# The first products of seven experts as seven products of quarters, with the differences of rows and weights formed on GpSimd

## The chip, the cores and the metric

One core of a Trainium2 chip runs the whole kernel. The metric is the device time of one execution in microseconds (us), the median of the runs. The core has five engines with queues of their own: TensorE (PE, matrix products), VectorE (DVE), ScalarE (ACT), GpSimd (POOL) and SyncE (SP, which here issues DMA transfers). GpSimd also issues the indirect transfers, which gather and scatter rows.

## The reference

The kernel computes a block of cross attention and then a mixture of experts, on 4 batches of 2048 tokens of width 512. The change lies in the experts. Of each of 8 experts the 1024 tokens with the largest weights are taken, and every one goes through two linear layers:

```python
x = x + xattn(layernorm(x), ctx)
...
vals, idx = jax.lax.top_k(caw.T, expert_capacity)          # 1024 tokens for each of 8 experts
tokens = x_flat[index].reshape(E, expert_capacity, hidden)  # 8 x 1024 x 512
inter = jax.nn.relu(jnp.einsum('ech,eih->eci', tokens, first_linear))   # 1024 x 512 by 512 x 1024
out = jnp.einsum('eci,ehi->ech', inter, second_linear)                  # 1024 x 1024 by 1024 x 512
out = out * vals[:, :, None]
final = jnp.zeros((n_tokens, hidden)).at[index].add(out)
```

All of it is float32. The kernel forms a float32 product from halves in float16: a value is written as high part plus low part, and of the four products of the parts three are summed (high by high, high by low, low by high).

## The kernel before

The kernel has one program for each engine, written out by hand. The order of the instructions in a program is the order in which its engine runs them, and semaphores hold an instruction until others are done. No planner is at work; what stands first in the code of an engine blocks what stands behind it.

The attention fills the first half of the time. From about 745 us the experts run one after the other. For expert e:

- **Tokens.** GpSimd gathers eight blocks of 128 token rows (`gather_x`, L581). ScalarE normalises a block (`norm_row`, L822) and copies it to float16, the high part (L836); VectorE forms the low part (L1729); SyncE issues a transposing DMA of both parts, 1024 columns (`x_T`, L412), into `xT`, from which the first products read. For expert 0 alone the transposes are products on TensorE.
- **Weights.** SyncE loads W1 and W2, 2 MB each (`load_w`, L404), into `stage1` and `stage2`. VectorE takes the maximum of each row of the weights in four pieces (L1678, L1682), GpSimd the maximum over the partitions (`weight_max`, L574, an all-reduce), VectorE makes a power of two of it (`weight_scale`, L1705 to L1710), and with this scale ScalarE writes the high part (`w_hi`, L817) and VectorE the low part (`w_lo`, L1717), in four pieces. The halves `w1s` and `w2s` exist twice, for even and odd experts.
- **First products** (`ffn1`, L1193): 16 groups, 12 matmuls each (4 slices of the 512 columns times three products of parts). A group makes 128 of the 1024 inner columns for 512 tokens. ScalarE applies relu and makes the high part (`h_hi`, L845), VectorE the low part (`h_lo`, L1753).
- **Second products** (`ffn2`, L1207): 8 blocks of 128 tokens, 24 matmuls each. VectorE multiplies a block by the gate and adds the rows that GpSimd gathered from the output (`gather_o`, L590; `y_row`, L1763), and GpSimd scatters the sum back (L595).

While expert e runs its second products, the tokens and W1 of e+1 are prepared; W2 of e+1 is converted during the first products of e+1. GpSimd's order in one expert is: eight gathers of tokens, eight gathers of output rows, the all-reduce for W1, eight scatters, the all-reduce for W2.

The attention uses GpSimd for additions too (`q_lo` L524, L530, L544, L550), and early for two all-reduces (`all_max`, L569). In the lists of instructions below an `ISA` row with names is an all-reduce. An `ISA` row without names stands where the program goes over from all-reduces to other operations of GpSimd or back.

## Time and profile before

| | |
|---|---|
| time, median of 3 runs | 1432.09 us (1432.07 to 1432.61) |
| the profiled execution | 1432.1 us |
| its span, first to last instruction | 1430.3 us |
| TensorE busy | 1305.6 us, 91% of the span |
| VectorE, ScalarE, GpSimd busy | 67%, 56%, 51% |
| mean granted clock of TensorE | 0.969 of full speed |

The engines work side by side, so the shares do not add up to 100%. The times of single instructions come from the one profiled execution. "Idle before" in a row is how long the engine stood still before the instruction, and the name behind the arrow is what released it; "issue" stands for time in which it waited for nothing that the profile shows. The second half of the kernel, the experts, is seen best in a timeline of TensorE and in the busy times of windows that are one block of products long.

### The profile page before, as it was taken

Reading aid. Unit: us, or ns where it says so; the run is one execution under the profiler, and the core shown is the slowest. Engines: PE = TensorE matmul, PEld = TensorE weight load, DVE = VectorE, ACT = ScalarE, POOL = GpSimd, SP = SyncE. Lnnn points to the kernel's source line nnn. Section 1 sums busy time; section 2 is a strip of 40 time slices with the busy share of each in tenths; the row PEclk is TensorE's granted clock in tenths of the full one; section 3 lists DMA queues with packets and bytes.
Section 4 is the critical chain, followed back from the end, with each engine's and each line's share of the span. In section 5 each row is a group of like instructions: output and inputs, shape, how many; then the busy total and the mean of one; then the engine's idle time right before and its main releaser. Section 6 shows DMA issues by size and latency. Waiting matters only on the chain.

```text
span 1430.3 us, 30524 instructions
## 1 busy us (share of the span) xinstructions
PE 1305.6 (91%) x12267; PEld 774.8 (54%) x12330; DVE 954.9 (67%) x1808; ACT 806.1 (56%) x1272; POOL 732.5 (51%) x781
## 2 busy tenths in 40 slices
PE   6648999989998999996749999999999999999996
PEld 3436777767676777774536444444444444444442
DVE  8779898989888787888765545454554545355421
ACT  4668888878997899997365415143341513334210
POOL 3378878877877778777323242232414133241301
PEclk9979999999998999998959999999999999999998
DMA  6158899978886687779443574556446465644401
GB/s 198 54 119 215 202 244 218 219 183 213 200 213 183 156 192 186 172 215 218 122 139 87 158 185 139 152 169 155 142 125 195 132 158 161 161 139 127 101 18 41
DMA packets 319574, 228.88 MB, mean 160 GB/s; under 512 B 253305, under 2 KB 253689, under 8 KB 319434
## 3 DMA queue, kind: packets, MB, share of 16 engines
q1 hardware_dynamic: 304074, 176.28, 49.4%
q0 software_dynamic: 15360, 50.66, 11.9%
q8 instruction: 97, 1.59, 0.4%
q14 instruction: 43, 0.35, 0.1%
HBM read 118.98 MB, written 50.86 MB: 119 GB/s over the span
## 4 chain that ended last, share of the span: by engine, by line
PE 74%; DVE 10%; POOL 6%; issue 3%; SPq 2%; ACT 2%; DMA 1%; DVEq 0%; POOLq 0%; ACTq 0%
PE ps L1207 23%; PE ps L1193 23%; PE ps L1093 9%; PE ps L1023 7%; PE ps L1074 3%; PE ps L1110 2%; PE ps L1007 2%; POOL sd L544 2%; SPq L391 1%; DVE sm L1458 1%; PE ps L1046 1%; DVE x L1480 1%; PE ps L996 1%; POOL oT L530 1%; POOL ph L550 1%
## 5 line engine op out<-in xcount | busy, mean ns | idle before, releaser
L1193 PE MATMUL ps<-xT,w1s 128*128 128x512 f16 (+1 forms) x1632 | 336.4, 369 | 1.9 <-DVE xT L1723 1.5
L1207 PE MATMUL ps<-w2s,hT 128*128 128x512 f16 x1536 | 332.8, 379 | 0.0
L845 ACT ACTIVATE hT<-ps 128x512 f16<-128x512 f32 (+1 forms) x136 | 77.8, 572 | 355.9 <-PE ps L1193 355.9
L1193 PEld LDWEIGHTS ps<-xT,w1s 128*128 128x128 f16 x1632 | 160.8, 99 | 175.3 <-issue 1.9
L1207 PEld LDWEIGHTS ps<-w2s,hT 128*128 128x128 f16 x1536 | 150.2, 98 | 181.3
L595 POOL DMA_INDIRECT out_dram<-ys,idx x64 | 71.8, 1122 | 278.3 <-DVE ys L1763 278.3
L1023 PE MATMUL ps<-xnT,wqh 128*128 128x256 f16 x1536 | 193.8, 277 | 7.6 <-ACT partq L733 7.6
L1093 PE MATMUL ps<-woh,oT 128*128 128x512 f16 x768 | 181.1, 384 | 10.7 <-POOL oT L530 4.8
L1753 DVE SCALAR_TENSOR_TENSOR hT<-ps,hT 128x512 f16<-128x512 f32 (+1 forms) x136 | 88.6, 658 | 138.4 <-ACT hT L845 138.3
L1763 DVE SCALAR_TENSOR_TENSOR ys<-ps,gs,og 128x512 f32<-128x512 f32 x64 | 48.1, 751 | 189.8 <-PE ps L1207 189.8
L550 POOL TENSOR_TENSOR ph<-sd,ph 128x1232 f16<-128x1232 f32 x64 | 162.3, 2536 | 18.7 <-ACT ph L756 18.1
L1023 PEld LDWEIGHTS ps<-xnT,wqh 128*128 128x128 f16 x1536 | 151.4, 100 | 29.8 <-ACT partq L733 5.9
L544 POOL TENSOR_TENSOR sd<-sd,rr 128x1232 f32<-128x1232 f32 x64 | 144.0, 2251 | 5.3
L1093 PEld LDWEIGHTS ps<-woh,oT 128*128 128x128 f16 x768 | 75.2, 99 | 93.6 <-POOL oT L530 8.9
L1074 PE MATMUL ps<-pT,vb 128*32 128x256 f16 (+1 forms) x2400 | 88.8, 282 | 22.3 <-DMA vb<-vsh 13.1
L524 POOL TENSOR_TENSOR qT<-partq,qT 128x256 f16<-128x256 f32 x128 | 87.3, 683 | 34.6 <-ACT partq L733 27.1
L1441 DVE SCALAR_TENSOR_TENSOR sd<-ps,lim,mx 128x1232 f32<-128x1232 f32 x64 | 96.0, 1500 | 6.5
L1458 DVE TENSOR_REDUCE sm<-sd 128x8 f32<-128x616 f32 x128 | 99.5, 783 | 0.0
L1429 DVE TENSOR_REDUCE ps<-ps 128x16 f32<-128x1232 f32 x64 | 91.2, 1424 | 7.4 <-PE ps L1046 7.4
L1480 DVE SCALAR_TENSOR_TENSOR x<-ps,scr,xr 128x512 f32<-128x512 f32 x64 | 48.0, 749 | 64.1 <-PE ps L1093 63.9
L581 POOL DMA_INDIRECT xg<-xrow_dram,gix x64 | 65.7, 1027 | 48.6 <-issue 48.6
L756 ACT CAST ph<-sd 128x1232 f16<-128x1232 f32 x64 | 77.8, 1215 | 22.1 <-POOL sd L544 22.1
(206 smaller groups left out, 1977.4 us busy)
## 6 DMA issues: line engine op xcount, KB each, us to landing
xr<-x SPq DMA_DIRECT2D x64, 256.0 KB, 3.4
xrow_dram<-x SPq DMA_DIRECT2D x64, 256.0 KB, 3.7
out_dram<-x SPq DMA_DIRECT2D x64, 256.0 KB, 4.2
stage<-w1T SPq DMA_DIRECT2D x8, 2048.0 KB, 9.6
stage<-w2T SPq DMA_DIRECT2D x8, 2048.0 KB, 8.4
xt<-x SPq DMA_DIRECT2D x59, 256.0 KB, 3.2
xs<-x SPq DMA_DIRECT2D x56, 256.0 KB, 4.1
wqf<-wq SPq DMA_DIRECT2D x1, 1024.0 KB, 7.3
```

Of the source, the lines that this page charges most:

```text
L524: pool.tensor_tensor(qT[:, G % 2, 1, g, :], partq[:, g % 2, :], qT[:, G % 2, 0, g, :], ALU.subtract).then_inc(S["qlo"], 1)
L544: pool.tensor_tensor(heads(t), heads(t), rr[:, t % 2, :].unsqueeze(2).to_broadcast([P, HEADS, NKV]), ALU.mult).then_inc(S["pn"], 1)
L550: pool.tensor_tensor(ph[:, t % 2, 1, 0:KALL], sd[:, t % SDB, :], ph[:, t % 2, 0, 0:KALL], ALU.subtract).then_inc(S["plo"], 1)
L1023: ins = pe.matmul(bA[n][:, 0:GW], wqh[:, b, k, g * P:(g + 1) * P], xnT[:, G % 2, 4 * a + k, :], start=(k == 0 and i == 0), stop=(k == 3 an ...
L1074: ins = pe.matmul(bA[n][strip, cols], vb[0:K, b, a, k, strip], pT[0:K, G % 2, d, c, :], start=(i == begins[j]), stop=(i == ends[j]), tile_ ...
L1093: ins = pe.matmul(bA[0][:, :], oT[:, G % 2, a, g, j * P:(j + 1) * P], woh[:, b, g, :], start=False, stop=(g == 3 and i == 2))
L1193: ins = pe.matmul(hb[z][:, 0:wide], w1s[e % 2][:, a, k, ic * P:(ic + 1) * P], xT[:, 4 * b + k, cols], start=(k == 0 and i == 0), stop=(k = ...
L1207: ins = pe.matmul(yb[z][:, :], hT[:, a, k, s * P:(s + 1) * P], w2s[e % 2][:, b, k, :], start=(k == 0 and i == 0), stop=(k == 7 and i == 2))
L1429: dve.tensor_reduce(four(raw), scores, AX_X, ALU.max).then_inc(S["raw"], 1)
L1441: dve.scalar_tensor_tensor(sd[:, t % SDB, :].rearrange("p (g j k) -> p g j k", g=4, j=4), scores, lim[:, 2:3], four(mx[:, t % 2, :]).unsqu ...
L1458: dve.tensor_reduce(sm[:, t % 2, hs], heads(t)[:, hs, :], AX_X, ALU.add).then_inc(S["sm"], 1)
L1753: dve.scalar_tensor_tensor(hT[:, 1, ic, cols], hb[(f - 1) % 4][:, 0:count * P], 0.0, hT[:, 0, ic, cols], ALU.max, ALU.subtract).then_inc(S ...
```

## The change

For experts 1 to 7 the first products are formed by the Strassen-Winograd scheme. W1 and the tokens are cut into quarters; seven products of quarters or of sums of quarters give the four quarters of the result. Each of the seven is formed in four parts (j = 0 to 3) of 128 inner columns, with 6 matmuls, so an expert has 28 such products, 168 matmuls instead of 192. They run in the order of the table `PRODUCTS`, as pairs (p, j). Expert 0 is left as it was. What comes with this:

- **Rows.** For a pair p of token blocks (p and p+4) ScalarE and VectorE halve the raw rows (`raw_hi`, `raw_lo`), SyncE transposes 1536 columns (`raw_T`), GpSimd forms four differences of 256 columns in place (`row_sums`, L678 to L684), these are halved (`sums_hi`, `sums_lo`) and transposed, 2048 columns (`sums_T`).
- **Weights.** GpSimd forms four sums of quarters of W1, 1024 columns each, in place (`weight_sum`, L695 to L701); seven left quarters are halved (`left_hi` on ScalarE, `left_lo` on VectorE). The converted weights `w1s` and `w2s` exist once, not twice; so W2 of an expert is converted during its own first products, once the second products of the preceding one are over.
- **Results.** ScalarE copies products 1, 6 and 7 out of the accumulators (`part_out`, 12 an expert), VectorE adds to these copies (`sum_up`, 12), and relu and halving follow (`sum_hi`, `last_hi`, `sum_lo`).
- **Order on GpSimd.** Gathers of tokens, four gathers of output rows, all-reduce for W1, sixteen row differences, then four times a scatter, a gather of output rows and a sum of weights, then four scatters and the all-reduce for W2.

```python
```diff
+PRODUCTS = ((1, 0), (2, 0), (5, 0), (6, 0), (1, 1), (7, 0),
+            (2, 1), (6, 1), (3, 0), (4, 0), (5, 1), (7, 1),
+            (1, 2), (2, 2), (3, 1), (6, 2), (4, 1), (5, 2), (7, 2),
+            (1, 3), (2, 3), (3, 2), (6, 3), (4, 2), (7, 3), (5, 3), (4, 3), (3, 3))
+CONVERTED = (1, 2, 4, 5, 7, 6, 3)
...
-        w1s = [sb("w1s0", [P, 2, 4, I], F16), None]
+        w1s = sb("w1s", [P, 2, 4, I], F16)
...
-            def x_T(e, s):
-                z = s % 4
-                sp.wait_ge(S["xlo"], 8 * e + s + 1)
-                if s == 0:
-                    sp.wait_ge(S["f1"], f1_count(e - 1, 15))
-                sp.dma_start_transpose(xT[:, :, s * P:(s + 1) * P], xh[:, z, :]).then_inc(S[f"xT{z}"], 16)
+            def raw_T(e, p):
+                z = p % 2
+                sp.wait_ge(S["xlo"], 8 + 2 * (4 * (e - 1) + p + 1))
+                if p == 0 and e == 1:
+                    sp.wait_ge(S["f1"], f1_count(0, 15))
+                elif p == 0:
+                    sp.wait_ge(S["prod"], m_count(e - 1, 3, 3))
+                sp.dma_start_transpose(xS[:, 0:12, p * P:(p + 1) * P], xh[z][:, 0:1536]).then_inc(S[f"xT{z}"], 16)
+            def sums_T(e, p):
+                z = p % 2
+                sp.wait_ge(S["tlo"], 4 * (e - 1) + p + 1)
+                sp.dma_start_transpose(xS[:, 12:28, p * P:(p + 1) * P],
+                                       xh[z][:, 1536:3584]).then_inc(S[f"xT{2 + z}"], 16)
...
-            for e in range(E):
+            for e in range(1, E):
+                load_w(e, 2)
+                raw_T(e, 0)
+                raw_T(e, 1)
+                sums_T(e, 0)
+                raw_T(e, 2)
+                sums_T(e, 1)
+                raw_T(e, 3)
+                sums_T(e, 2)
+                sums_T(e, 3)
                 if e + 1 < E:
-                    load_w(e + 1, 2)
-                for s in range(8):
-                    if e + 1 < E:
-                        x_T(e + 1, s)
-                    if s == 5 and e + 2 < E:
-                        load_w(e + 2, 1)
+                    load_w(e + 1, 1)
...
+            def row_sums(e, p):
+                q = 4 * (e - 1) + p
+                b11, b21 = xg[:, p, 0:256], xg[:, p, 256:512]
+                b12, b22 = xg[:, p + 4, 0:256], xg[:, p + 4, 256:512]
+                pool.wait_ge(S["xlo"], 8 + 2 * (q + 1))
+                pool.tensor_tensor(b11, b12, b11, ALU.subtract).then_inc(S["tsum"], 1)
+                pool.wait_ge(S["tsum"], 4 * q + 1)
+                pool.tensor_tensor(b12, b22, b12, ALU.subtract).then_inc(S["tsum"], 1)
+                pool.wait_ge(S["tsum"], 4 * q + 2)
+                pool.tensor_tensor(b22, b22, b11, ALU.subtract).then_inc(S["tsum"], 1)
+                pool.wait_ge(S["tsum"], 4 * q + 3)
+                pool.tensor_tensor(b21, b21, b22, ALU.subtract).then_inc(S["tsum"], 1)
+            def weight_sum(e, n):
+                k = 4 * (e - 1) + n
+                a11, a12, a21, a22 = left[1], left[2], left[7], left[4]
+                if n == 0:
+                    pool.wait_ge(S["w1lo"], w1_count(e, 3))
+                else:
+                    pool.wait_ge(S["wsum"], k)
+                if n == 0:
+                    ins = pool.tensor_tensor(a22, a21, a22, ALU.add)
+                elif n == 1:
+                    ins = pool.tensor_tensor(a21, a11, a21, ALU.subtract)
+                elif n == 2:
+                    ins = pool.tensor_tensor(a11, a22, a11, ALU.subtract)
+                else:
+                    ins = pool.tensor_tensor(a12, a12, a11, ALU.subtract)
+                ins.then_inc(S["wsum"], 1)
...
             weight_max(0, 2)
-            for s in range(8):
-                gather_o(0, s)
             for e in range(E):
                 if e + 1 < E:
-                    for s in range(8):
+                    for s in (0, 4, 1, 5, 2, 6, 3, 7):
                         gather_x(e + 1, s)
-                if e:
-                    for s in range(8):
-                        gather_o(e, s)
+                for s in range(4):
+                    gather_o(e, s)
                 if e + 1 < E:
                     weight_max(e + 1, 1)
+                    for p in range(4):
+                        row_sums(e + 1, p)
                 for s in range(8):
                     scatter(e, s)
+                    if s < 4:
+                        gather_o(e, s + 4)
+                    if e + 1 < E and s < 4:
+                        weight_sum(e + 1, s)
                 if e + 1 < E:
                     weight_max(e + 1, 2)
...
+            def left_hi(e, n):
+                p, c = CONVERTED[n], w_scale(e, 1)
+                if n == 0 and e == 1:
+                    act.wait_ge(S["f1"], f1_count(0, 15))
+                elif n == 0:
+                    act.wait_ge(S["prod"], m_count(e - 1, 3, 3))
+                if n == 0:
+                    act.wait_ge(S["w1s"], e + 1)
+                if n >= 3:
+                    act.wait_ge(S["wsum"], 4 * (e - 1) + n - 2)
+                act.activation(left_s[p][:, 0], left[p], ACT.Copy, scale=scr[:, 40 + c:41 + c]).then_inc(S["w1hi"], 1)
...
+                for n, (p, j) in enumerate(PRODUCTS):
+                    if sum_of(n - 2):
+                        sum_hi(e, *sum_of(n - 2))
+                    if p in (1, 6, 7):
+                        part_out(e, p, j)
+                    if p == 4:
+                        last_hi(e, j)
+                    if p == 6:
+                        w_hi(e, 2, j)
+                    if e + 1 < E and (p, j) == (5, 2):
+                        norm_row(e + 1, 0)
+                    if e + 1 < E and (p, j) == (3, 2):
+                        norm_row(e + 1, 4)
+                    if e + 1 < E and (p, j) == (5, 3):
+                        raw_hi(e + 1, 0)
...
+            def product(e, p, j):
+                bank = hb[{2: 2, 3: 3, 5: 3}.get(p, j % 2)]
+                if p == 1 and j == 0:
+                    pe.wait_ge(S["w1lo"], w1_count(e, 3))
+                    pe.wait_ge(S["xT0"], 32 * e)
+                    pe.wait_ge(S["xT1"], 32 * e)
+                if p == 5 and j == 0:
+                    pe.wait_ge(S["w1lo"], w1_count(e))
+                    pe.wait_ge(S["xT2"], 32 * e)
+                    pe.wait_ge(S["xT3"], 32 * e)
+                if p == 1 and j >= 2:
+                    pe.wait_ge(S["hlo"], h_count(e, 21, j - 2))
+                if p == 2 and j:
+                    pe.wait_ge(S["sum"], c_count(e, 11, j - 1))
+                if p == 5 and j:
+                    pe.wait_ge(S["sum"], c_count(e, 12, j - 1))
+                if p == 6:
+                    pe.wait_ge(S["part"], u_count(e, 1, j))
+                if p == 7:
+                    pe.wait_ge(S["part"], u_count(e, 6, j))
+                if p == 4:
+                    pe.wait_ge(S["part"], u_count(e, 7, j))
+                if p == 3:
+                    pe.wait_ge(S["sum"], c_count(e, 22, j))
+                fresh = p in (1, 2, 5)
+                for c in range(2):
+                    for i, (a, b) in enumerate(((0, 0), (0, 1), (1, 0))):
+                        ins = pe.matmul(bank[:, :], left_s[p][:, a, c, j * P:(j + 1) * P], xS[:, right_s[p][b] + c, :],
+                                        start=(fresh and c == 0 and i == 0), stop=(c == 1 and i == 2), skip_group_check=True)
+                ins.then_inc(S["prod"], 1)
...
+                weight_scale(e, 1)
+                if e == 1:
+                    raw_lo(1, 0)
+                raw_lo(e, 1)
+                sums_lo(e, 0)
+                raw_lo(e, 2)
+                y_row(e - 1, 0)
+                sums_lo(e, 1)
+                raw_lo(e, 3)
+                for n in range(3):
+                    left_lo(e, n)
+                y_row(e - 1, 1)
+                sums_lo(e, 2)
+                sums_lo(e, 3)
+                y_row(e - 1, 2)
+                weights = weight_max(e, 2)
+                steps(weights, 2)
+                left_lo(e, 3)
+                y_row(e - 1, 3)
+                steps(weights, 1)
+                left_lo(e, 4)
+                y_row(e - 1, 4)
+                steps(weights, 9)
+                left_lo(e, 5)
+                y_row(e - 1, 5)
+                left_lo(e, 6)
+                y_row(e - 1, 6)
+                gates(e)
+                y_row(e - 1, 7)
+                weights = weight_max(e + 1, 1) if e + 1 < E else iter(())
+                for n, (p, j) in enumerate(PRODUCTS):
+                    if n and PRODUCTS[n - 1][0] == 4:
+                        sum_lo(e, 21, PRODUCTS[n - 1][1])
+                    if sum_of(n):
+                        sum_up(e, *sum_of(n))
+                    if sum_of(n - 2):
+                        sum_lo(e, *sum_of(n - 2))
+                    if n == 1:
                         weight_scale(e, 2)
                         gate_scale(e)
-                    if n in (5, 7, 9, 11):
-                        w_lo(e, 2, (n - 5) // 2)
-                    if n == 14 and e + 1 < E:
-                        steps(weight_max(e + 1, 1), 9)
-                for s in range(8):
-                    if e + 1 < E:
-                        turn_x(e + 1, s)
-                        if s == 7:
-                            gates(e + 1)
-                    y_row(e, s)
-                    if e + 1 < E:
-                        if s == 0:
-                            weight_scale(e + 1, 1)
-                        if 1 <= s < 5:
-                            w_lo(e + 1, 1, s - 1)
-                        if s == 7:
-                            steps(weight_max(e + 1, 2), 9)
+                    if (p, j) in ((6, 1), (1, 2), (6, 2), (1, 3)):
+                        steps(weights, 1)
+                    if (p, j) == (6, 3):
+                        steps(weights, 9)
+                    if e + 1 < E and (p, j) == (4, 3):
+                        raw_lo(e + 1, 0)
+                    if p == 7:
+                        w_lo(e, 2, j)
+                sum_lo(e, 12, 3)
```
```

Three places in the lists of instructions show what is moved. First GpSimd, from the scatters of one expert to the all-reduce for W1 of the next but one, before (`scr` holds maxima, `xg` token rows, `og` output rows):

```order
L595 DMA out_dram<-ys,idx 8192x512 x8
L574 ISA scr<-scr 128x1
L581 DMA xg<-xrow_dram,gix 128x528 x8
L590 DMA og<-out_dram,gix 128x512 x8
L574 ISA scr<-scr 128x1
```

The same place now, from the third scatter round of an expert on (`stage_139` is W1's buffer):

```order
L706 DMA out_dram<-ys,idx 8192x512
L669 DMA og<-out_dram,gix 128x512
L701 TENSOR_TENSOR stage_139<-stage_139 128x2x512
L706 DMA out_dram<-ys,idx 8192x512 x4
L649 ISA
L649 ISA scr<-scr 128x1
L658 DMA xg<-xrow_dram,gix 128x528 x8
L669 DMA og<-out_dram,gix 128x512 x4
L649 ISA scr<-scr 128x1
L678 ISA
L678 TENSOR_TENSOR xg<-xg 128x256
L680 TENSOR_TENSOR xg<-xg 128x256
```

The all-reduce for W2 now stands behind the sums of weights and the scatters, with an ISA row without names ahead of it, and another such row stands ahead of the row differences.

Second VectorE, around the scale of W2, which is the TENSOR_SCALAR to RECIPROCAL on `scr`; before:

```order
L1763 SCALAR_TENSOR_TENSOR ys<-ps,gs,og 128x512
L1678 TENSOR_REDUCE amx<-stage_140 128x1 x4
L1682 TENSOR_REDUCE scr<-amx 128x1
L1753 SCALAR_TENSOR_TENSOR hT<-ps,hT 128x512 x4
L1705 TENSOR_SCALAR scr<-scr 128x1
L1707 TENSOR_SCALAR scr<-scr 128x1
L1709 COPY scr<-scr 128x1
L1710 RECIPROCAL scr<-scr 128x1
```

And now (`wq_142` holds left quarters, `running` the copies of products, `stage_141` is W2's buffer):

```order
L1950 SCALAR_TENSOR_TENSOR wq_142<-stage_139,scr,wq_142 128x1024
L2013 SCALAR_TENSOR_TENSOR ys<-ps,gs,og 128x512
L1987 COPY gate<-xg 128x8
L2013 SCALAR_TENSOR_TENSOR ys<-ps,gs,og 128x512
L1974 TENSOR_TENSOR running<-ps,running 128x512
L1926 TENSOR_SCALAR scr<-scr 128x1
L1928 TENSOR_SCALAR scr<-scr 128x1
L1930 COPY scr<-scr 128x1
L1931 RECIPROCAL scr<-scr 128x1
L1994 TENSOR_SCALAR gs<-gate,scr 128x8
L1979 SCALAR_TENSOR_TENSOR hT<-running,hT 128x512
L1974 TENSOR_TENSOR running<-ps,running 128x512
```

W2's scale stood behind four groups of the first products; it now stands behind the first sum of products, the last two rows of the preceding expert are written just ahead of it, and the low part of the inner values and the next sums are queued behind it.

Third ScalarE at the start of an expert's products, now (`w2s` is the first quarter of W2's high part):

```order
L954 ACTIVATE wq_142<-stage_139,scr 128x1024 x3
L982 COPY running<-ps 128x512
L988 ACTIVATE hT<-running 128x512
L982 COPY running<-ps 128x512
L931 ACTIVATE w2s<-stage_141,scr 128x1024
L982 COPY running<-ps 128x512 x2
```

The last two rows are those of products (1,1) and (7,0); the quarter of W2 stands ahead of them.

## Rows read from the trace of the kernel before

**Rows 1.** The page: busy times with shares; the chain that ended last, by engine.

```profile
PE 1305.6 (91%) x12267; PEld 774.8 (54%) x12330; DVE 954.9 (67%) x1808; ACT 806.1 (56%) x1272; POOL 732.5 (51%) x781
...
PE 74%; DVE 10%; POOL 6%; issue 3%; SPq 2%; ACT 2%; DMA 1%; DVEq 0%; POOLq 0%; ACTq 0%
```

**Rows 2.** Timeline of TensorE late in the experts: start, duration, line, operation.

```profile
1126.75 41.60 PE L1207 MATMUL ps<-w2s,hT 128*128 128x512 f16 x192
1168.19 41.60 PE L1193 MATMUL ps<-xT,w1s 128*128 128x512 f16 x192
```

**Rows 3.** Window of the second block: busy PE, PEld, DVE, ACT, POOL; clock, DMA, GB/s.

```profile
1168.19:1209.63 41.44, 41.44 (x193) 18.78 (x192) 22.68 (x32) 13.11 (x19) 17.52 (x18) 1.00 0.58 167
```

**Rows 4.** Groups of GpSimd, 150 to 650 us: busy us, mean ns, idle before.

```profile
L550 POOL TENSOR_TENSOR ph<-sd,ph 128x1232 f16<-128x1232 f32 x52 | 131.9, 2536 | 16.5 <-ACT ph L756 16.3
...
L524 POOL TENSOR_TENSOR qT<-partq,qT 128x256 f16<-128x256 f32 x104 | 69.9, 672 | 3.9 <-ACT partq L733 3.9
```

**Rows 5.** Groups of three engines, a block of second products and one of first.

```profile
L1753 DVE SCALAR_TENSOR_TENSOR hT<-ps,hT 128x512 f16<-128x512 f32 x16 | 11.0, 690 | 16.9 <-ACT hT L845 16.9
...
L595 POOL DMA_INDIRECT out_dram<-ys,idx x8 | 9.1, 1139 | 31.1 <-DVE ys L1763 31.1
L590 POOL DMA_INDIRECT og<-out_dram,gix x8 | 8.1, 1012 | 2.4 <-issue 2.4
...
L1717 DVE SCALAR_TENSOR_TENSOR w2s<-stage,scr,w2s 128x1024 f16<-128x1024 f32 x4 | 5.1, 1285 | 1.4 <-ACT w2s L817 1.4
...
L817 ACT ACTIVATE w2s<-stage,scr 128x1024 f16<-128x1024 f32 x4 | 4.6, 1141 | 0.0
```

**Rows 6.** Instructions of L569 and L524 on GpSimd: ns min/median/max, first and last start.

```profile
L569 POOLq MODIFY_POOL_CONFIG  x2: 11/11/11, 39.3 to 39.3; - x2
...
L524 POOLq MODIFY_POOL_CONFIG  x4: 83/83/83, 17.7 to 48.0; - x4
```

**Rows 7.** Timeline, 40 to 56 us, of VectorE and GpSimd.

```profile
41.08 2.27 DVE L1369 TENSOR_REDUCE scr<-wof 128x1 f32<-128x2048 f32 x1
...
44.89 0.38 POOL L569 PARTITION_ALL_REDUCE scr<-scr  x1 [5.79 <-issue]
...
55.52 0.66 POOL L524 TENSOR_TENSOR qT<-partq,qT 128x256 f16<-128x256 f32 x1 [7.54 <-issue]
```

**Rows 8.** Landing of transposes (L412): 1131 to 1158.5, then 1159 to 1170.

```profile
DMA to landing us min/median/max: 3.0/3.5/4.2
...
DMA to landing us min/median/max: 7.0/8.4/9.7
```

**Rows 9.** Timeline of VectorE and GpSimd at the end of an expert.

```profile
1168.49 0.75 DVE L1763 SCALAR_TENSOR_TENSOR ys<-ps,gs,og 128x512 f32<-128x512 f32 x1 [3.75 <-PE ps L1207]
...
1170.04 0.98 POOL L595 DMA_INDIRECT out_dram<-ys,idx  x1 [4.20 <-DVE ys L1763]
1174.04 0.35 POOL L574 PARTITION_ALL_REDUCE scr<-scr  x1 [3.02 <-DVE scr L1682]
...
1179.99 0.14 DVE L1705 TENSOR_SCALAR scr<-scr 128x1 int32<-128x1 int32 x1
...
1180.43 0.15 DVE L1710 RECIPROCAL scr<-scr 128x1 f32<-128x1 f32 x1
```

**Rows 10.** Timeline of GpSimd and VectorE in the attention.

```profile
296.85 2.52 POOL L550 TENSOR_TENSOR ph<-sd,ph 128x1232 f16<-128x1232 f32 x1
296.94 2.47 DVE L1548 TENSOR_TENSOR dd<-dd,stt 128x16 f32<-128x16 f32 x1 [2.08 <-POOL stt L506]
```

**Rows 11.** TensorE's idle stretch there (timeline), and the window behind it.

```profile
300.82 0.90 PE L1007 MATMUL ps<-identf,x 128*128 128x128 f32 x3 [3.84 <-DVE xnT L1424]
...
300.60:303.90 3.30, 3.08 (x15) 2.35 (x16) 3.19 (x7) 0.59 (x1) 3.26 (x3) 0.50 1.07 207
```

**Rows 12.** Timeline of TensorE and GpSimd at the start of expert 0's second products.

```profile
795.23 5.13 PE L1207 MATMUL ps<-w2s,hT 128*128 128x512 f16 x23
...
798.97 0.35 POOL L574 PARTITION_ALL_REDUCE scr<-scr  x1 [8.73 <-DVE scr L1682]
```

236 lines of the change are left out of this document (178 added, 58 removed).

## The prediction

> **What bounds the kernel now.** I read the page first. TensorE is busy 91% of a span of 1430.3 us, and the chain that ended last runs 74% through it; the reader is to see that no other engine has more than 10% of that chain [rows 1]. Next the timeline of TensorE late in the experts: the second products of one expert begin at 1126.75, the first products of the next at 1168.19, each an unbroken run of 192 matmuls [rows 2]. From start to start that is 41.44, 0.2158 us a matmul. The window of the first products, the block that the change rewrites, says the rest: TensorE full for 41.44 us at the granted clock 1.00, VectorE busy 22.7 of them, ScalarE 13.1, GpSimd 17.5 [rows 3]. So in an expert only TensorE sets the time, and the others have spare time. Fewer matmuls are worth their full price, but only as long as no other engine's chain becomes longer than the blocks it lies beside.
>
> **What is removed.** Seven products of quarters with 6 matmuls, four times, are 168 where 192 stood: 24 x 0.2158 = 5.18 us an expert, 36.3 over experts 1 to 7. A product of six lasts 1.295. If nothing waited, the end would be 1432.1 - 36.3 = 1395.8; the sum is made on the profiled execution, 1432.1 with what lies around its span, which is the median of the runs to 0.01.
>
> **What is added on GpSimd.** Per expert 16 subtractions of 256 columns and 4 sums of 1024. The nearest rows are the two-input operations of the attention: 672 ns for 256 columns, 2536 for 1232 [rows 4]. Between them lie 1.864 us for 976 columns, 1.91 ns a column with 0.18 fixed, so 1024 columns take about 2.14; in proportion to the 1232 row alone 2.11. Their outputs are float16, here it is float32; bounds 0.6 to 0.75 and 1.9 to 2.54. I take 0.67 and 2.13. Scatters and gathers keep 1.14 and 1.01 and some 0.3 between them [rows 5].
>
> The order adds something else: between operations of two kinds on GpSimd stands a row that names no tensor. Before, such rows stand only in the attention and once ahead of the first expert's weights; now two more stand for each expert 1 to 7, one ahead of the all-reduce of W2's maximum (I call it A), one ahead of the row differences (B). The trace lists them as MODIFY_POOL_CONFIG, at 39.3 for L569 and, the last of them, at 48.0 for L524 [rows 6]. What one costs is seen there: the all-reduce that follows the one at 39.3 starts at 44.89, after 5.79 idle put down to nothing ("issue"), although the reduce it awaits had ended at 41.08 + 2.27 = 43.35; and the addition after the one at 48.0 starts at 55.52, after 7.54 of such idle [rows 7]. So from the row to the first operation pass 5.6 and 7.5. Bounds for either: if the stretch begins only once the input is there, 44.89 - 43.35 = 1.5; if A is like the second, 7.5. I take 5.55 for A, which like that row stands ahead of an all-reduce, and 7.5 for B, which stands ahead of an addition.
>
> The Trainium skill ("GPSIMD Engine Reference", 2.1 Instruction dispatch) says that the first call to a freshly loaded GpSimd kernel pays for the load of its code, about 6 us, without an instruction in the profile. By it A and B cost 6 each, and the sum below would be 7 x 0.45 = 3 us higher. The trace agrees, with 5.6 and 7.5.
>
> **The chain of one expert e**, counted from the start of the second products of e-1; its own products are due at 41.44, product number n (from 0) at 41.44 + 1.295 n.
>
> Row differences: W2's load goes out just ahead of the first transpose. In the trace transposes behind a 2 MB load land after 7.0 to 9.7, otherwise after 3.0 to 4.2 [rows 8]. So pairs 0 and 1 of the halved rows, whose buffers pairs 2 and 3 take, are free at about 9 to 12. Then for pair 3 a cast of 512 columns and one of 256, their low parts (0.69 for 512 as L1753 [rows 5], the casts no longer), a y_row of 0.75 [rows 9], the low parts of the sums of pair 1 (1024 columns, 1.28 as L1717 [rows 5]), which stand ahead on VectorE, bring its differences to about 16. They take 4 x 0.67 + 3 x 0.09 = 2.95: end 19, and 2 more for a collision of the kind below: 21. Bounds 18 and 23. B is over by then, save in expert 1.
>
> Four rounds follow: scatter 1.42, gather 1.31, sum 2.13, together 4.86: 21 + 19.4 = 40.4. Last left quarter: 1.14 on ScalarE and 1.28 on VectorE, 43.0 with the hand-offs; product (5,0), n = 2, is due at 44.03. In time by a microsecond.
>
> Scatters 4 to 7: y_row 6 and 7 stand behind the last left quarters on VectorE, 0.75 each and the gates: 44.7. Before, y_row 7 from 1168.49 ended at 1169.24 and its scatter ran from 1170.04 to 1171.02 [rows 9]; so scatter 7 ends 1.8 after y_row 7, at 46.5. Now A, 5.55: the all-reduce at 52.1, 0.35 long: 52.4. W2's scale (four operations from 1179.99 to 1180.58 before [rows 9]): 53.1. The first W2 quarter on ScalarE, which is ordered ahead of the copy that product (6,1) needs: 1.14 and, for 512 columns, 0.69 at most [rows 5], and hand-offs: 55.1. Product (6,1) is n = 7, due at 50.5. **Stall 4.6.** Before, the all-reduce at 1174.04 was read only at 1179.99: the same chain had 5.6 us to spare, and in its new place it has none.
>
> Collisions: GpSimd now works from SBUF while VectorE runs operations with two SBUF inputs. In the attention a VectorE operation of 16 columns, started 0.09 behind a GpSimd one of 2.52, took 2.47 and ended with it [rows 10]. Low parts of left quarters meet the sums in this way; two such waits in an expert that are not hidden, partly overlapped, I put at 0.8 (0 to 3).
>
> The Trainium skill ("SBUF — State Buffer", Who interferes with whom) says that such a pair of instructions shares a port pair as an exclusive lock, the later blocked in full. The trace agrees, with those 2.47 us for 16 columns. If one meeting on the path blocked a sum's whole 2.1, the stall would be 6.7 with 4.6 + 2.1, and the sum 9 higher.
>
> Behind the stall VectorE has work left over, as it was blocked at W2's scale: a low part of W2 1.28, a quarter of W1's maximum, 1024 columns too, and three sums or low parts of 512 columns at 0.69, the last of which product (5,1) awaits: 4.6 in all, and some 0.3 for each of five hand-offs. The W2 quarter being there at 54.3 + 0.8, that is 61.2, where (5,1) is due 3 products after (6,1), at 55.9 + 3.9 = 59.8; as some of it goes on beside ScalarE's waits I put 1.2. Its like at the end, where the last sum has only one product of 1.3 to be done in: 0.5. **Together 1.7** (0 to 3).
>
> The clock: after an idle stretch of 3.84 at 300.82 the granted clock was 0.50 for 3.3 us [rows 11], where the expert blocks have 1.00 [rows 3]. Half speed for 3.3 us costs 1.7, and a stall longer than that one, as these are, should cost it too: once an expert. Bounds 0 and 3.3.
>
> Expert 1 has no products before it in which B could pass: its W1 all-reduce stood at 798.97, 3.7 behind the start of expert 0's second products at 795.23 [rows 12]. With 0.35 and 7.5 its row differences start at 11.6, and four pairs with collisions end at 26.5 instead of 21: **5.5 more.**
>
> **The sum.** Gain 36.3. Stalls 7 x (4.6 + 0.8 + 1.7) = 49.7, expert 1 5.5, clock 7 x 1.7 = 11.9: 67.1. Net 30.8 slower: 1432.1 + 30.8 = 1462.9, say 1463.
>
> **Rivals.**
> Forecast, A decides: 60% (1445 to 1486).
> A is hidden (other side): the stretch runs beside the scatters, or is over at once. Then the scale is there at 47.6, (6,1) is ready at 49.5 and not late; left are 1.7 of VectorE and 0.4 at (5,0): 5.18 - 2.1 = 3.1 gained an expert, 21 in all, 1411. For it: the row itself lasts 11 to 83 ns [rows 6]; against: what came behind it [rows 7]. With A the product is ready at 49.5 + 0.8 + A - 0.1, so the change stops paying where A passes about 2.8 (a stall of 2.7, 1.7, and a seventh of expert 1's 5.5 make 5.2). 12%. With A at its lower bound 1.5: stall 1.4 + 1.7, no clock loss, gain 14.6 less 5.5: 1423. 8%.
> A beside the fastest row chain: scatter 7 then follows y_row 7 of a block that ends at 41.44, at 44.3; stall 2.4 + 1.7, no clock loss: gain 7.6 less 5.5, 1430. 6%.
> GpSimd's sums are the bound, not A: with 2.54 as the 1232 row, and differences that end at 23, the sums end at 44, the last left quarter at 46.8, (5,0) waits 2.8, and A follows later by as much as the rounds: stall 8.4 + 1.7, 34 slower, with 5.5 and 11.9 1484. For it: between the transposes and the last sum GpSimd has no idle time, so each us there counts. Against: it needs two upper bounds at once. 13%.
> Everything hidden, 1396: 1%. The forecast without its clock term is 1451 and lies in its range.
>
> **Chances.** About 0.2%, 2.9 us, is what a measurement of this kernel can tell. Faster 0.20 (1411, 1423, 1396 less some of the second), same 0.05, slower 0.75. The range 1420 to 1488 leaves out most of the 1411 case and the tail above; the forecast's own is 1445 to 1486.
>
> **What would show it.** A wait of about 5 us ahead of product (6,1) or (2,1) in every expert 1 to 7, released by ScalarE's copy, with GpSimd idle by "issue" for 5.5 ahead of the all-reduce at L649 and no such idle ahead of L678 save in expert 1. Clock 0.5 behind it. (5,0) waiting little. Wrong it would be if the all-reduce starts within a microsecond of scatter 7, or if the long wait is at (5,0) on the left quarters.

## The result and the profile after

The changed kernel takes 1505.73 us (1503.19 to 1507.93), the kernel before 1432.69 on the same chips: ratio 1.0508, 95% interval 1.0496 to 1.0519. The direction was forecast, the size was not: 73 us slower instead of 31, and outside the range of 1420 to 1488. The profiled execution has a span of 1502.3, 72.0 more than before.

The busy times of the page of after answer to [rows 1]:

```profile
PE 1304.8 (87%) x12099; PEld 765.5 (51%) x12162; DVE 1076.1 (72%) x1941; ACT 890.6 (59%) x1405; POOL 954.0 (64%) x921
```

168 matmuls fewer are there (12267 to 12099), but TensorE is busy for as long as before, 1304.8 against 1305.6. So the time of the removed matmuls was not saved: the remaining ones ran more slowly. GpSimd is busy for 221 us longer. The list of waits of TensorE says where it stands still (us in all, times, longest):

```profile
PE ps L1405 <- ACT running L982: 40.0, 7, 6.4
PE ps L1405 <- DVE wq L1950: 33.0, 7, 8.7
...
PE ps L1425 <- DVE ys L2013: 2.5, 1, 2.5
PE ps L1405 <- DVE running L1974: 1.7, 7, 0.2
```

L1405 are the products. One wait in each of seven experts is for ScalarE's copy, the one forecast at product (6,1), 5.7 us on average. Another, 4.7 on average, is for a left quarter at product (5,0), and that product was to be in time. The timeline of TensorE for expert 3, whose chain begins at 986.21, answers to [rows 2]:

```profile
986.21 41.60 PE L1425 MATMUL ps<-w2s,hT 128*128 128x512 f16 x192
1027.65 2.75 PE L1405 MATMUL ps<-xS,wq 128*128 128x512 f16 x12
1034.72 8.88 PE L1405 MATMUL ps<-xS,wq 128*128 128x512 f16 x30 [4.32 <-DVE wq L1950]
1049.44 27.78 PE L1405 MATMUL ps<-xS,wq 128*128 128x512 f16 x120 [5.84 <-ACT running L982]
1077.46 1.47 PE L1405 MATMUL ps<-xS,wq 128*128 128x512 f16 x6 [0.24 <-DVE running L1974]
1078.76 41.60 PE L1425 MATMUL ps<-w2s,hT 128*128 128x512 f16 x192
```

Two products of 6 matmuls run, then comes the wait for the left quarters at (5,0); five products later the wait at (6,1); the other 21 products run almost without a pause. The windows of TensorE there (columns as in [rows 3]; the number before the DMA share is the granted clock) show half speed behind each wait, as in [rows 11]:

```profile
1027.70:1030.30 2.60, 2.60 (x13) 1.03 (x11) 1.85 (x2) 0.00 (x0) 2.38 (x2) 1.00 0.27 101
...
1034.80:1037.30 2.50, 2.50 (x7) 0.85 (x8) 1.85 (x4) 0.61 (x1) 1.69 (x2) 0.50 0.57 134
...
1049.50:1052.00 2.50, 2.50 (x7) 0.83 (x8) 2.09 (x3) 1.00 (x2) 1.89 (x3) 0.50 0.73 204
```

The chain ahead of the two waits stands in the timeline of GpSimd and, in one row, VectorE:

```profile
1007.46 1.72 POOL L684 TENSOR_TENSOR xg<-xg 128x256 f32<-128x256 f32 x1
...
1020.78 1.03 POOL L706 DMA_INDIRECT out_dram<-ys,idx  x1 [0.17 <-issue]
1021.83 1.28 DVE L1950 SCALAR_TENSOR_TENSOR wq<-stage,scr,wq 128x1024 f16<-128x1024 f32 x1 [2.71 <-ACT wq L954]
1022.11 1.90 POOL L669 DMA_INDIRECT og<-out_dram,gix  x1 [0.31 <-issue]
1024.03 2.36 POOL L699 TENSOR_TENSOR stage<-stage 128x1024 f32<-128x1024 f32 x1
...
1029.82 2.35 POOL L701 TENSOR_TENSOR stage<-stage 128x1024 f32<-128x1024 f32 x1
...
1037.40 0.97 POOL L706 DMA_INDIRECT out_dram<-ys,idx  x1 [0.30 <-issue]
1046.66 0.38 POOL L649 PARTITION_ALL_REDUCE scr<-scr  x1 [8.29 <-issue]
```

The last row difference ends at 1007.46 + 1.72 = 1009.18, the last sum of weights at 1032.17, scatter 7 at 1038.37; then GpSimd stands still for 8.29 us for nothing that the profile names, and W2's all-reduce follows. Set against the chain of the prediction, in us from 986.21:

| step | predicted | measured | behind by | of that new |
|---|---|---|---|---|
| last row difference ends | 21 | 22.97 | 2.0 | 2.0 |
| last sum of weights ends | 40.4 | 45.96 | 5.6 | 3.6 |
| scatter 7 ends | 46.5 | 52.16 | 5.7 | 0.1 |
| W2's all-reduce starts | 52.1 | 60.45 | 8.4 | 2.7 |
| product (6,1) starts, due at 50.5 | 55.9 | 63.23 | 7.3 | -1.1 (0.8 for collisions is in 55.9) |

Three terms were too small: the row differences (2.0 late at their end), the four rounds of scatter, gather and sum (19.4 predicted, 23.0 measured), and the stretch A (5.55 predicted, 8.1 measured here from the row on GpSimd's queue to the all-reduce, run 5). The experiments take the last two apart; the row differences are read from the trace alone.

### The profile page after: what moved, and what is told of

Read it like the earlier page. It is cut to its first block and busy times, and to the rows that moved or that the text cites. A ratio compares the mean times of both kernels' runs of the same rounds, so it can differ in the third digit from the quotient of the medians.

```text
span 1502.3 us, 30729 instructions
## 1 busy us (share of the span) xinstructions
PE 1304.8 (87%) x12099; PEld 765.5 (51%) x12162; DVE 1076.1 (72%) x1941; ACT 890.6 (59%) x1405; POOL 954.0 (64%) x921
## 5 line engine op out<-in xcount | busy, mean ns | idle before, releaser
L1405 PE MATMUL ps<-xS,wq 128*128 128x512 f16 x1176 | 288.0, 409 | 74.8 <-ACT running L982 40.0
L1405 PEld LDWEIGHTS ps<-xS,wq 128*128 128x128 f16 x1176 | 120.5, 104 | 241.1 <-ACT running L982 43.5
L1277 PE MATMUL ps<-woh,oT 128*128 128x512 f16 x768 | 178.9, 381 | 10.4 <-POOL oT L605 4.7
L954 ACT ACTIVATE wq<-stage,scr 128x1024 f16<-128x1024 f32 x49 | 54.7, 1143 | 129.5 <-POOL stage L697 32.4
L1950 DVE SCALAR_TENSOR_TENSOR wq<-stage,scr,wq 128x1024 f16<-128x1024 f32 x49 | 68.7, 1424 | 74.7 <-ACT wq L954 74.7
L706 POOL DMA_INDIRECT out_dram<-ys,idx x64 | 71.9, 1123 | 71.0 <-DVE ys L2013 60.8
L649 POOL PARTITION_ALL_REDUCE scr<-scr x15 | 5.5, 366 | 151.3 <-DVE scr L1903 94.7
L669 POOL DMA_INDIRECT og<-out_dram,gix x64 | 88.8, 1388 | 19.4 <-issue 19.4
L658 POOL DMA_INDIRECT xg<-xrow_dram,gix x64 | 70.7, 1105 | 47.4 <-issue 47.4
## 6 DMA issues: line engine op xcount, KB each, us to landing
stage<-w1T SPq DMA_DIRECT2D x8, 2048.0 KB, 10.4
```

The costliest lines, as they stand in the source:

```text
L669: pool.indirect_dma_start(og[:, s % 4, :], None, out, rows(gix, e, s), bounds_check=N - 1, oob_is_err=False).then_inc(S[f"g_o{s % 4}"], 16)
L1277: ins = pe.matmul(bA[0][:, :], oT[:, G % 2, a, g, j * P:(j + 1) * P], woh[:, b, g, :], start=False, stop=(g == 3 and i == 2))
L1405: ins = pe.matmul(bank[:, :], left_s[p][:, a, c, j * P:(j + 1) * P], xS[:, right_s[p][b] + c, :], start=(fresh and c == 0 and i == 0), sto ...
```

## Experiments

Theory from here on: the start of (6,1) is set by one chain on GpSimd, row differences, rounds, last scatters, A; the start of (5,0) by the same chain up to the last sum. Rivals are named with each run.

**1. All sums on VectorE (sums_dve).** The row differences stand behind `raw_lo`, the weight sums behind the third left quarter; GpSimd has neither, and so no rows without names.

```diff
-                    for p in range(4):
-                        row_sums(e + 1, p)          # on GpSimd
...
-                        weight_sum(e + 1, s)
...
+                raw_lo(e, 1)
+                row_sums(e, 1)                      # on VectorE
...
+                for n in range(4):
+                    weight_sum(e, n)
```

Expected: 

> The changed kernel with row differences and sums of weights on VectorE instead of GpSimd; GpSimd does transfers and all-reduces alone, so that no row without names stands in its expert part. Theory (GpSimd's chain to product (5,0) and the stretch A ahead of W2's all-reduce set the two waits): both waits vanish, no half clock, the 28 products of an expert take 36.3 to 37 us: 1396 to 1406. Rival (VectorE is the next bound, as it takes 16 x 0.35 + 4 x 1.2 = 10.4 us more an expert and left quarters, y_row and sums of products queue there): a wait of 3 us or more stays at (5,0) or (5,1), 1425 or more.

Measured: 1409.94 us, 0.9836 of before (0.9820 to 0.9853). Both waits are gone, and the time lies a little above the range of the theory. What is left shows in the timeline of TensorE, a second product block that waits for a row of VectorE:

```profile
957.11 26.06 PE L1389 MATMUL ps<-w2s,hT 128*128 128x512 f16 x120
984.66 15.71 PE L1389 MATMUL ps<-w2s,hT 128*128 128x512 f16 x72 [1.49 <-DVE ys L2009]
```

So 22 of the 36 us of the matmuls are had here, and what ate them in the changed kernel came with the sums on GpSimd, not with the products. VectorE takes 0.42 us for a row difference and 1.23 for a sum of weights, where GpSimd took 0.73 and 2.36.

**2. Only the weight sums on VectorE (weights_dve).** The second half of the diff above, without the first.

Expected: 

> Only the sums of weights on VectorE; the row differences and both GpSimd stretches A and B stay. Theory: the wait at (5,0) goes, the last left quarter being there well before 44; W1's load starts earlier and is over when A begins, so A is 5.8 as in expert 7 of the changed kernel; the wait at (6,1) shrinks to 2.5 to 5 us; 1430 to 1455. Rival (late row differences or VectorE hold up (5,0)): the wait there stays at 3 us or more, over 1465.

Measured: 1457.85 us, 1.0179 (1.0162 to 1.0196). The list of waits of TensorE:

```profile
PE ps L1385 <- ACT running L962: 30.8, 7, 5.2
PE ps L1405 <- DVE ys L2011: 13.3, 7, 8.3
```

The wait at (5,0) is gone, so the rounds made it. The wait at (6,1), now L1385 on L962, is still there, 4.4 on average: A remains. The time is 3 us above what was expected, and two things were not expected. The second row is one: the weight sums stand ahead of y_row 1 on VectorE, and the second products wait for that row, 8.3 us in expert 1. The other is A, which was to be 5.8. From the row on GpSimd's queue to the all-reduce it took 6.7 to 8.7 in experts 1 to 6 and 5.7 in expert 7. In expert 3 the row stands at 1022.1, and W1's load, issued at 1016.05, landed 10.7 later, at 1026.75, so it was not over when A began:

```profile
1028.76 0.38 POOL L649 PARTITION_ALL_REDUCE scr<-scr  x1 [6.91 <-issue]
```

**3. No all-reduce for W2 (no_w2_reduce).**

```diff
-                if e + 1 < E:
-                    weight_max(e + 1, 2)            # GpSimd, behind the last scatter
...
+                elif e and m == 2:
+                    r = scr[:, 10 + w_scale(e, 1):11 + w_scale(e, 1)]
```

Expected: 

> The changed kernel without the all-reduce of W2's maximum in experts 1 to 7: W2's scale is made from W1's maximum. The stretch A now stands ahead of the next W1 all-reduce, where nothing waits for it. Theory: the wait at (6,1) is below 1 us, (5,0) stays at 3.7 to 5; of the 40 us the waits at (6,1) go and half clock behind them, 7 x 1.9: 1445 to 1460. Rival (the wait at (6,1) is the backlog of VectorE and ScalarE behind late left quarters): over 3 us stay there, above 1485.

Measured: 1459.93 us, 1.0186 (1.0162 to 1.0209), 45.8 below the changed kernel. Its waits:

```profile
PE ps L1403 <- DVE wq L1950: 32.8, 7, 8.7
PE ps L1403 <- DVE running L1974: 5.1, 13, 1.7
```

The wait at (6,1) is gone and (5,0) is as it was, 32.8 against 33.0. What stands between GpSimd's last scatter and the scale of W2 made it, and not a backlog behind late left quarters.

**4. The same switches in the kernel before (before_tt).**

```diff
                     weight_max(e + 1, 1)
+                    pool.tensor_tensor(warm[:, 1:2], warm[:, 0:1], warm[:, 0:1], ALU.add)
```

Expected: 

> The kernel before with one addition of a single column on GpSimd behind the W1 all-reduce of each expert, so that stretches A and B stand in every expert 1 to 7, but nothing else is changed. Theory (a stretch costs only where the chain behind it has no time to spare; here W2's all-reduce has 5.6 us and its input comes 3 us behind the last scatter): 1432 to 1436, with idle 5.5 to 8 ahead of the operations on GpSimd. Rival (each stretch holds up the core): 7 x 12 us slower, 1500 or more.

Measured: 1432.87 us against 1432.26, ratio 1.0005 (0.9996 to 1.0015). The stretches are there, in the timeline of GpSimd late in the experts:

```profile
1137.79 0.18 POOL L669 TENSOR_TENSOR warm<-warm 128x1 f32<-128x1 f32 x1 [7.11 <-issue]
...
1176.94 0.38 POOL L574 PARTITION_ALL_REDUCE scr<-scr  x1 [6.09 <-issue]
```

and they cost nothing, because the scale of W2 is not read before 1180 there [rows 9]. So a stretch has no fixed price; its price is the time by which it exceeds the slack of the chain behind it. From the row to the all-reduce A took 5.6 to 6.1 in the seven experts here.

**5. W1's load behind the all-reduce (w1_late).** In the changed kernel A was not the same in all experts. The instructions of L649 on GpSimd's queue in expert 3 and in expert 7 (columns as in [rows 6]):

```profile
L649 POOLq MODIFY_POOL_CONFIG  x2: 60/60/60, 1038.6 to 1038.6; - x2
...
L649 POOLq MODIFY_POOL_CONFIG  x2: 39/39/39, 1410.3 to 1410.3; - x2
```

The all-reduce of expert 3 is the one at 1046.66 above; that of expert 7 stands in the timeline of GpSimd:

```profile
1416.11 0.38 POOL L649 PARTITION_ALL_REDUCE scr<-scr  x1 [6.06 <-issue]
```

From the row to the all-reduce it is 8.1 in expert 3 (8.0 to 8.6 in experts 1 to 6) and 5.8 in expert 7, behind which no W1 is left to load. In expert 3 SyncE issues that load ahead of the row:

```profile
1034.69 0.38 SPq L467 DMA_DIRECT2D stage<-w1T  x1
```

It lands 10.4 later, at 1045.1, so it lies beside A but for the last 1.6 us.

```diff
                 if e + 1 < E:
+                    sp.wait_ge(S["w2r"], e + 1)
                     load_w(e + 1, 1)
...
-                    if (p, j) in ((6, 1), (1, 2), (6, 2), (1, 3)):
+                    if (p, j) in ((6, 2), (5, 2), (7, 2), (1, 3)):
```

Expected: 

> The changed kernel with the load of the next W1 held back until W2's all-reduce is done, and the pieces of W1's maximum on VectorE moved a few products back to match. Theory (stretch A takes 8.1 us in experts 1 to 6 and 5.8 in expert 7 because in the first six the 2 MB load of W1 runs beside it): A takes 5.8 in every expert, product (6,1) comes 2.3 earlier in six, 1505 - 14 = 1491, if the later maximum costs nothing. Rival (A is longer for another reason, as GpSimd's scatters landing): still 8.1, 1505 or more.

Measured: 1496.92 us, 1.0453 (1.0425 to 1.0482). In the timeline of GpSimd, expert 3 again:

```profile
1036.48 0.98 POOL L707 DMA_INDIRECT out_dram<-ys,idx  x1 [0.30 <-issue]
...
1043.76 0.38 POOL L650 PARTITION_ALL_REDUCE scr<-scr  x1 [6.31 <-issue]
```

The idle time is 6.31 instead of 8.29: the load beside it made A longer, by 2.0. From the row to the all-reduce A is 5.6 to 6.1 in all seven experts. Of the 14 us expected at the end 9 came. Product (6,1) starts 12.5 earlier, added up over the experts, but the products behind it take 4.6 longer, 3.3 of it in small waits that were not there (6 more for ScalarE, and 4.0 us in all for VectorE's sums instead of 1.7).

How much the load adds seems to go by when it ends: in experts 1 to 6 of the changed kernel the all-reduce starts 1.2 to 2.1 us after the load has landed, and in five of the six of run 2, where the load starts earlier, 1.4 to 2.4 after it (3.9 in expert 1). That A waits for the end of the load is read from these two kernels; no run varied the end of a load that lies beside A, with all else kept, to show it.

**6. Low parts that read one operand from PSUM (lo_psum).** The gather of the round at 1022.11 took 1.90, those of the kernel before 1.01 [rows 5], and VectorE's low part began 0.28 before it and lasted until 1023.11, 0.9 before the gather's end. In this run three of the seven low parts are left out: the operation in their place takes as long, 1.28, but reads one operand from PSUM.

```diff
+                if p == 2 and j == 0:
+                    pe.wait_ge(S["w1lo"], w1_count(e, 6))
...
-                dve.scalar_tensor_tensor(left_s[p][:, 1], left[p], scr[:, 40 + c:41 + c], left_s[p][:, 0], ALU.mult,
-                                         ALU.subtract).then_inc(S["w1lo"], 1)
+                other = ps[:, 2:4, :] if 3 <= n < 6 else left_s[p][:, 0]
+                dve.scalar_tensor_tensor(left_s[p][:, 1], left[p], scr[:, 40 + c:41 + c], other, ALU.mult,
+                                         ALU.is_ge if 3 <= n < 6 else ALU.subtract).then_inc(S["w1lo"], 1)
```

Expected: 

> The changed kernel in which the low parts of three left quarters are formed from the quarter and a bank of PSUM instead of two operands in SBUF; the values are wrong, the durations of the operation alike, and product (2,0) waits for the sixth low part. Theory (gathers and scatters of the rounds take 1.9 instead of 1.0 because the low part on VectorE, which starts 0.3 us ahead of them, shuts GpSimd out for its 1.28): gathers behind the sums at 1.0 to 1.1, rounds 4.8 to 4.9, the wait at (5,0) shorter by 2 to 3 and product (6,1) 2.5 to 3.5 earlier: 1482 to 1490. Rival (a gather right behind a sum on GpSimd is slow by itself): 1.9 stay, 1503 to 1507.

Measured: 1487.50 us, 1.0388 (1.0361 to 1.0416). A round of it in the timeline of GpSimd:

```profile
1015.49 1.03 POOL L706 DMA_INDIRECT out_dram<-ys,idx  x1 [0.17 <-issue]
1016.83 1.03 POOL L669 DMA_INDIRECT og<-out_dram,gix  x1 [0.31 <-issue]
1017.88 2.36 POOL L699 TENSOR_TENSOR stage<-stage 128x1024 f32<-128x1024 f32 x1
1020.41 1.03 POOL L706 DMA_INDIRECT out_dram<-ys,idx  x1 [0.17 <-issue]
...
1026.66 1.85 POOL L706 DMA_INDIRECT out_dram<-ys,idx  x1 [0.31 <-issue]
```

The gather takes 1.03 and the round 4.92 (1015.49 to 1020.41) instead of 5.77 (the scatters at 1020.78 and, by the same row one round on, 1026.55). The last low part still reads two operands from SBUF, and the scatter beside it (last row) still takes 1.85. So a low part that reads two operands from SBUF holds up a transfer that GpSimd issues. The list of waits of TensorE shows what it is worth:

```profile
PE ps L1407 <- ACT running L982: 55.0, 7, 8.4
...
PE ps L1407 <- DVE wq L1953: 12.7, 8, 2.5
```

The wait for the left quarters falls from 33.0 to 12.7, and the one at (6,1) grows from 40.0 to 55.0: TensorE reaches (6,1) sooner, but (6,1) itself starts only about 2.5 earlier (60.8 into the chain of expert 3 instead of 63.2), as A stands behind the rounds. Each weight sum starts a left quarter, and its low part then meets the gather of the next round: the collision is built into the order.

The Trainium skill ("SBUF — State Buffer", Who interferes with whom) puts this as an exclusive lock on a shared port pair, between a VectorE instruction with two SBUF inputs and a GpSimd instruction that reads SBUF. This run agrees, for a gather as the GpSimd instruction: with one input taken from PSUM the 1.90 become 1.03.

**7. TensorE kept busy in the two waits (warm).**

```diff
+                if (p, j) == (5, 0):
+                    junk(e, 20)                     # matmuls into a free bank that nobody reads
+                if (p, j) == (6, 1):
+                    junk(e, 34)
```

Expected: 

> The changed kernel with 20 matmuls that nobody reads ahead of product (5,0) and 34 ahead of product (6,1), so that TensorE works instead of standing still in the two waits. Theory (the start of (6,1) is set by GpSimd's chain alone, so the half clock behind (5,0) costs nothing at the end, but that behind (6,1) does): the clock stays at 1.00 in the products, (6,1) starts as late as before, 28 products end 1.9 us earlier in each of 7 experts: 1491 to 1494. Rival (both half clocks add up): 1475. Rival (the clock is not tied to standing still): 1505 or more.

Measured: 1503.24 us, 1.0498 (1.0475 to 1.0522), so no change that the intervals tell from the changed kernel's 1.0508, and not the 1491 to 1494 of the theory. The timeline of TensorE in expert 2:

```profile
960.28 4.06 PE L1415 MATMUL ps<-xS,wq 128*128 128x512 f16 x18 [0.39 <-ACT running L982]
965.61 22.19 PE L1415 MATMUL ps<-xS,wq 128*128 128x512 f16 x102 [1.28 <-DVE running L1984]
```

and the window of the second of these rows:

```profile
965.60:987.80 22.20, 22.19 (x102) 9.88 (x102) 17.96 (x25) 13.32 (x22) 7.33 (x8) 1.00 0.33 97
```

The clock is 1.00 and (6,1) starts as late as before (62.7 us into the chain of expert 2, in both), so the half clock ahead of it was hidden. Experts 2 to 6 are alike in this. In experts 1 and 7 the 34 matmuls were too many and (6,1) starts 1.9 later than in the changed kernel, and in expert 1 the wait at (5,0) is still 4.4, with a mean clock of 0.67 in the five products behind it. But behind (6,1) TensorE at full speed now waits 1.28 for VectorE's sum, which at half speed was in time. The prediction counted 1.7 for the clock and 1.7 for VectorE's backlog and added them up; they are largely the same time. The 21 products behind (6,1) take 29.3 in expert 3 of the changed kernel (1049.44 to 1078.76) against 27.2 at full speed without waits, 2.1 more in place of 3.4; the mean over the seven experts is 2.5 more. In this run they take 29.1 in experts 2 to 6, where the changed kernel takes 29.8 on average: the clock gives back 0.7 there. From expert 0's second products to the end the profiled execution is 4.7 shorter than the changed kernel's, but what lies ahead of that took 4.1 longer.

**8. A better order on VectorE (sums_dve2).** As run 1, with y_row 1 ahead of the left quarters.

```diff
                 row_sums(e, 3)
+                y_row(e - 1, 1)
                 for n in range(3):
                     left_lo(e, n)
                 for n in range(4):
                     weight_sum(e, n)
-                y_row(e - 1, 1)
```

Expected: 

> As sums_dve, with the second row block (y_row 1) moved on VectorE ahead of the left quarters. Theory (what sums_dve loses against 1396 is first of all the wait of second product block 5 for y_row 1, 0.2 to 2.0 us in six of seven experts, 7.7 in all): 1401 to 1403. Rival (VectorE is full and the wait moves to a later block or to (5,0)): 1408 to 1412.

Measured: 1402.67 us, 0.9801 of before (0.9776 to 0.9825), with a span of 1399.4: faster than either kernel. Its busy times on the page:

```profile
PE 1273.1 (91%) x12099; PEld 757.9 (54%) x12162; DVE 1126.3 (80%) x2081; ACT 889.5 (64%) x1405; POOL 743.5 (53%) x781
```

and the only wait of its products in the list of TensorE's waits:

```profile
PE ps L1369 <- DVE running L1970: 4.0, 13, 0.6
```

TensorE's busy time is now 32.5 us below that of before: most of the 36.3 us of the removed matmuls is saved.

**9. The stretch alone (dve2_switch).** Run 8 with the line of run 4.

Expected: 

> sums_dve2 with one addition of a single column on GpSimd behind the W1 all-reduce of each expert, as in before_tt: stretches A and B are back, and nothing else. In sums_dve2 W2's all-reduce stands at 4.2 behind the start of the products, right behind scatter 7, and W1's next load starts 2.7 ahead of the end of scatter 7. Theory (A alone, beside W1's load, 8.1 us long, makes (6,1) wait about 5.5, and half clock behind it 0.5 to 1.9): 1438 to 1452. Rival (without GpSimd's sums there is time enough for A, as in before_tt): 1402 to 1406.

Measured: 1452.14 us, 1.0130 (1.0113 to 1.0147): one addition of a column an expert costs 47 us by the ratios to before (49.5 by the medians of runs 8 and 9), some 7 an expert. The wait in the list of TensorE:

```profile
PE ps L1370 <- ACT running L947: 36.7, 7, 6.6
```

and the timeline of GpSimd behind scatter 7 of expert 3:

```profile
1011.28 0.97 POOL L674 DMA_INDIRECT out_dram<-ys,idx  x1 [0.30 <-issue]
1020.66 0.38 POOL L649 PARTITION_ALL_REDUCE scr<-scr  x1 [8.41 <-issue]
```

5.2 of the 7 are the wait; the rest lies in the products behind it, where the clock is at half speed at first (0.50 in 1023.5 to 1026.0) and VectorE has a backlog. B is back too, but TensorE shows no wait for what stands behind it. Even with a chain that has no sums on it A decides; the prediction's rival of that kind, A beside the fastest row chain (1430), had A at 5.55 and no clock loss.

**10. No sums at all (no_sums).** Neither row differences nor sums of weights on any engine.

Expected: 

> The changed kernel without any row difference or sum of weights: the quarters themselves are halved and multiplied, with the same shapes and transposes. What is left out is the arithmetic of the differences. Theory (TensorE is the bound once nothing waits): 1395 to 1400, that is 2 to 6 us below sums_dve2 and 36 below the kernel before. Rival (transposes, copies and sums of products hold up TensorE by themselves): 1405 or more.

Measured: 1402.58 us, 0.9778 (0.9761 to 0.9794), which the intervals do not tell from run 8 (0.9801), so what run 8 gives away to the sums is too small to be seen here. It lies above the 1395 to 1400 that was expected, by the waits that the products have among themselves, 0.34 and 0.24 in nearly every expert, some 4 us in all, and by a start of expert 0's second products at 798.09 in its profiled execution, where before had 795.23 [rows 12].

## Why the prediction was right and wrong

**What bounds the kernel, and what is removed: right.** 24 matmuls an expert are worth nearly what was counted: run 8 is 30.4 us faster than the before of its own runs (1433.02), and its waits of 4.0 account for most of the 5.9 that lack to 36.3.

**The mechanism at (6,1): right.** A stretch of nothing ahead of W2's all-reduce, in every expert 1 to 7, makes (6,1) wait for ScalarE's copy; runs 3 and 9 show it from both sides. (6,1) waited 5.7 on average. Two of the prediction's other signs failed. (5,0) did not wait little but 4.7, nearly as long as (6,1), and a long wait there for the left quarters was named as a sign of being wrong. And the idle stretch ahead of L678 (B) stands in every expert 1 to 7 and not in expert 1 alone, 6.8 to 7.3 us; but it is over 2.1 us into the chain of expert 3, and the last pair there starts at 16.1, as counted.

**Its size: wrong.** Three steps of the chain failed, and each of them was a term put too small. One is "I take 5.55 for A", 2.7 of the 7.3 us by which (6,1) starts later than predicted in expert 3. A measured 8.0 to 8.6 in six experts and 5.8 in the seventh. The row from which 5.55 came [rows 7] had no 2 MB load beside it (the DMA engines were busy 0.00 of the time from 39.3 to 44.9); in the changed kernel W1's load is freed by the last left quarter and so runs beside A in six of seven experts. The case for 7.5 was written down as a bound, but for another reason. The largest, 3.6, is the four rounds, and the third, 2.0, the row differences; both are taken up under (5,0) below.

The Trainium skill ("GPSIMD Engine Reference", 2.1 Instruction dispatch) gives about 6 us for the load of a GpSimd kernel. The 5.8 of expert 7 and the 6.1 of idle time in run 4 agree; the 8.1 beside a load differ, and there the measurement decides. Of the prediction's "5.6 and 7.5" only the 5.6 agrees with it.

**"In time by a microsecond" at (5,0): wrong.** The rounds took 5.75 instead of 4.86. Of the 0.9 a round 0.87 are the gather that meets the low part (run 6) and 0.2 the sum of weights, 2.36 for the 2.13 worked out from float16 rows; scatter and gaps are 0.2 shorter than counted. The prediction had the collision, but put it at 0.8 an expert for VectorE's operations; it did not see that GpSimd's own transfers are shut out, nor that the sum of one round sets off the low part that the next round meets. The row differences end at 23.0, at the upper bound that was given: those of the last pair take 1.6 to 1.7 each beside low parts on VectorE, where others take 0.73. It looks like the same collision, but no run changes it by itself.

**The rival "GpSimd's sums are the bound, not A"** (13%, 1484) had a wait of 2.8 at (5,0), where 4.7 was measured on average. This rival had late rounds, but A still at 5.55. Both were too long at once: the excess of the rounds and that of A lie one behind the other on one chain, and add up at (6,1).

**VectorE's backlog and the clock, 3.4 together: too much,** 2.5 measured on average. With the clock at 1.00 the backlog alone makes (5,1) wait 1.28 (run 7), close to the 1.2 that was counted for it; with half clock the two overlap. The half clock behind (5,0) costs nothing at the end, as (6,1) does not start earlier without it.

**Expert 1:** 5.5 more were predicted; (6,1) came 70.6 into its chain instead of some 63, so 7 to 8 more. The row differences began at 11.0 there (11.6 counted) but ended at 30.2 instead of 26.5: with their collisions the four pairs took 19.1, where 14.9 was counted.

**The sum with measured terms.** Late starts of (6,1) against 50.5: 12.2, 12.7, 13.4, 12.3, 12.6 and 9.9 in experts 2 to 7, 20.1 in expert 1, together 93.2; behind them 17.4 for the slower products; less 36.3; less 1.9, as the experts began that much earlier. 72.4, where the spans differ by 72.0.

## What to carry to other kernels

When a row of the trace gives the price of a new wait, look also at what else is running at the old place and at the new one: the same stretch was 5.6 to 6.1 us alone and mostly 8.0 to 8.6 beside a large load. Count a chain on one engine with everything on it that can be shut out by another engine, transfers included, and put the terms of one chain one behind the other rather than into rival cases. And an engine that seems to have time to spare, like GpSimd here, may have a price for being asked to do a second kind of work; VectorE, 80% busy with them, carried the same sums at no cost that run 10 could tell.

## What the runs showed that was not expected

- A stretch behind a change of the kind of operation on GpSimd grows from 5.8 to 8.1 us beside a 2 MB load, and shrinks again when that load is held back (idle time 8.29 to 6.31). With the load begun earlier it was 6.7 to 8.7 (run 2).
- A gather or scatter that GpSimd issues took about 1.0 us, and 1.85 to 1.90 where a low part on VectorE with two operands in SBUF began 0.28 ahead of it; with one of them in PSUM a gather took 1.03.
- Matmuls that nobody reads, 54 an expert, kept the granted clock at 1.00 in the products of experts 2 to 7 and did not shorten the kernel by an amount that can be told (ratio 1.0498 beside 1.0508): at full speed TensorE then waited for VectorE's sum (1.28).
